# Rounded parts of the feed-forward weights: casting DMAs in place of GpSimd passes

**Profiler page.** One profiled execution on the slowest core, in us unless ns is written; L12 is line 12 of the kernel. 1 busy time (PEld: TensorE's weight loads), 2 busy tenths in 40 slices (PEclk: granted clock), 3 DMA queues, 4 the chain that ended last, 5 costly groups with the idle time before them and its releaser, 6 DMA issues.

```text
span 431.5 us, 6288 instructions
## 1 busy us (share of the span) xinstructions
PE 361.1 (84%) x2435; PEld 305.4 (71%) x2435; DVE 301.0 (70%) x491; ACT 146.8 (34%) x279; POOL 156.4 (36%) x79
## 2 busy tenths in 40 slices
PE   8892499899986939999706999887998988989896
PEld 7882246588986939987303569675898877978795
DVE  4689638986688697764203333878679899799866
ACT  6244010315221211219100011365545355544562
POOL 3339309010072492027930000326052835538200
PEclk9998557999998988999955555989698999899899
DMA  8801042220000031001005000000011202200001
GB/s 293 357 1 57 18 173 94 95 110 2 0 2 0 2 121 81 0 2 45 18 18 206 2 0 2 0 2 1 1 55 47 102 0 100 64 36 0 0 0 44
DMA packets 9245, 23.17 MB, mean 54 GB/s; under 512 B 4118, under 2 KB 6022, under 8 KB 7558
## 3 DMA queue, kind: packets, MB, share of 16 engines
q1 hardware_dynamic: 9222, 22.85, 14.5%
HBM read 21.48 MB, written 1.36 MB: 53 GB/s over the span
## 4 chain that ended last, share of the span: by engine, by line
PE 45%; DVE 33%; DMA 7%; issue 6%; ACT 4%; SPq 3%; POOL 2%; DVEq 0%; ACTq 0%; POOLq 0%
PE ps L454 42%; DVE hid_lo L1031 6%; DVE lin L1399 5%; DMA v<-values_by_rows 4%; DVE prod L1031 3%; DVE hid_hi L1311 3%; DVE vb L1031 3%; DMA a_raw<-in_att 2%; DVE qz_b L1031 2%; SPq L321 2%; DVE hid L1031 2%; DVE glu L1429 2%; PE ps L576 1%; ACT hid_hi L834 1%; POOL rstd L363 1%
## 5 line engine op out<-in xcount | busy, mean ns | idle before, releaser
L386 POOL TENSOR_TENSOR f<-f_raw,one 128x1538 fp32r<-128x1538 f32 (+2 forms) x20 | 53.5, 2674 | 122.9 <-PE ps L454 105.4
L454 PE MATMUL ps<-f,hid_hi 128*128 128x192 f32 (+1 forms) x480 | 64.7, 279 | 16.1 <-DVE hid_lo L1031 15.9
L454 PE MATMUL ps<-x_hi,f 128*128 128x296 f32 x288 | 70.6, 329 | 8.4 <-DVE glu L1429 8.3
L454 PEld LDWEIGHTS ps<-f,hid_hi 128*128 128x128 f32 (+1 forms) x480 | 58.7, 190 | 19.5 <-DVE hid_lo L1031 13.1
L454 PE MATMUL ps<-x_rest,f 128*128 128x296 f32 x288 | 65.9, 312 | 0.0
L388 POOL TENSOR_TENSOR f<-f_raw,f 128x1538 fp32r<-128x1538 f32 (+2 forms) x20 | 63.4, 3172 | 1.6
L1031 DVE TENSOR_TENSOR hid_lo<-hid,hid_hi 128x592 fp32r<-128x592 f32 (+1 forms) x49 | 53.2, 1089 | 6.7 <-ACT hid_hi L834 5.3
L454 PEld LDWEIGHTS ps<-x_hi,f 128*128 128x128 f32 x288 | 48.7, 203 | 12.7 <-DVE glu L1429 9.6
L454 PEld LDWEIGHTS ps<-x_rest,f 128*128 128x128 f32 x288 | 50.2, 202 | 0.0
L454 PE MATMUL ps<-x_lo,f 128*128 128x296 f32 x144 | 45.1, 313 | 0.0
L454 PE MATMUL ps<-kb_a,qz_a 128*111 128x296 f32 (+1 forms) x64 | 33.3, 613 | 13.9 <-DVE qz_a L1031 13.9
(11 more groups left out here) (150 smaller groups left out, 611.8 us busy)
## 6 DMA issues: line engine op xcount, KB each, us to landing
f_raw<-in_ffn SPq DMA_DIRECT2D x8, 1057.0 KB, 4.9
f_raw<-in_ffn SPq DMA_DIRECT2D x4, 1344.0 KB, 9.7
px_raw<-in_x SPq DMA_DIRECT2D x6, 296.0 KB, 5.4
a_raw<-in_att SPq DMA_DIRECT2D x1, 1152.0 KB, 8.3
v<-values_by_rows SPq DMA_DIRECT2D x6, 148.0 KB
values_by_rows<-v_rows SPq DMA_DIRECT2D x4, 192.0 KB, 2.0
a_raw<-in_att SPq DMA_DIRECT2D x1, 768.0 KB, 4.3
cl<-in_late SPq DMA_DIRECT2D x1, 624.0 KB, 12.2
```

What stands on the lines that cost most here:

```text
L386: pool.tensor_tensor(hi, raw, one[:, 0:1].broadcast_to(list(raw.shape)), ALU.mult).then_inc(hi_sem, 1)
L454: return pe.matmul(o, lhs, rhs, start=start, stop=stop, skip_group_check=True)
```

**Old kernel.**

- median of 3 runs: 432.34 us (431.49 to 436.96)
- profiled execution: 433.29 us, span in the trace 431.5 us
- granted TensorE clock, mean: 0.869
- busy: TensorE / VectorE / ScalarE / GpSimd: 84% / 70% / 34% / 36%
- 20 copies to `hi` (L386) on GpSimd: 53.5 us
- 20 subtractions to `lo` (L388) on GpSimd: 63.4 us
- DMA queues, share of 16 engines: 14.5%, all transfers of data from hardware queues
- TensorE idle ahead of its products: vb 18.2, hid_lo 15.9, qz_a 13.9, glu 8.3 us

**Reference program.**

```python
h = gelu(einsum('tc,ech->eth', xt, w1) + b1)          # layer 0: E=4, C=192, H=768
out_all = einsum('eth,ehc->etc', h, w2) + b2          # the token's expert is picked
...
h = _swiglu(einsum('th,ehf->tef', t, w1) + b1)        # layer 1: E=16, 192 -> 2*192
y = einsum('tei,eih->teh', h, w2) + b2
out = einsum('teh,te->th', y, full_w) * K             # the gates, 4 of 16 not zero
```

**Modification.** The `hi` part of the feed-forward weights is no longer written by a GpSimd pass from the raw buffer. A DMA of GpSimd's queue reads the same weights from DRAM a second time and casts float32 to float32r. GpSimd then waits for it and makes the subtraction, as before. In layer 0 the DMAs of experts 0 and 1 are both issued at the first one's turn. In layer 1 both DMAs of a pair, up and down, are issued ahead of the two subtractions. The semaphores of the copies go, and with them one signal of VectorE that nothing waits for.

```diff
+            def rounded0(e):
+                pool.dma_start(f0[:, e % 2, 0, :], ffn0[e], max_dma_last_dim=FFN0_N * 2).then_inc(hi_in[e % 2], 16)
+
+            def rest_of(raw, hi, lo, hi_sem, hi_count, lo_sem):
+                pool.wait_ge(hi_sem, hi_count)
+                pool.tensor_tensor(lo, raw, hi.bitcast(F32), ALU.subtract).then_inc(lo_sem, 1)
...
                 if e >= 2:
                     pool.wait_ge(down0_done, CHUNKS0 * (e - 1))
-                split(f0_raw[:, e % 2, :], f0[:, e % 2, 0, :], f0[:, e % 2, 1, :], f0_hi_ready, e + 1, f0_lo_ready)
+                if e != 1:
+                    rounded0(e)
+                if e == 0:
+                    rounded0(1)
+                rest_of(f0_raw[:, e % 2, :], f0[:, e % 2, 0, :], f0[:, e % 2, 1, :], hi_in[e % 2], 16 * (e // 2 + 1), f0_lo_ready)
...
                 if not first:
                     pool.wait_ge(lin_done, i * (2 * UNITS) + UNITS * (q - 1))
-                split(f1_raw[:, q, 0:UP1_N], up1[:, q, 0, :], up1[:, q, 1, :], up1_hi,
-                      q + 1 if first else i * 2 + (q + 1), up1_lo)
+                weights = ffn1[q] if first else ffn1[bass.ds(i * 2 + q, 1)].rearrange("a p c -> (a p) c")
+                pool.dma_start(up1[:, q, 0, :], weights[:, 0:UP1_N]).then_inc(hi_in[q], 16)
                 if not first:
                     pool.wait_ge(down1_done, i * (2 * UNITS) + UNITS * (q - 1))
-                split(f1_raw[:, q, UP1_N:], down1[:, q, 0, :], down1[:, q, 1, :], down1_hi,
-                      q + 1 if first else i * 2 + (q + 1), down1_lo)
+                pool.dma_start(down1[:, q, 0, :], weights[:, UP1_N:]).then_inc(down1_hi_in[q], 16)
+                count = 16 if first else i * 16 + 16
+                rest_of(f1_raw[:, q, 0:UP1_N], up1[:, q, 0, :], up1[:, q, 1, :], hi_in[q], HI_BEFORE_PAIRS + count, up1_lo)
+                rest_of(f1_raw[:, q, UP1_N:], down1[:, q, 0, :], down1[:, q, 1, :], down1_hi_in[q], count, down1_lo)
```

More of the change, by code:

```diff
@@ L256, in vit_tower @@
         f1_in = [sem(f"f1_in{i}") for i in range(2)]
+        hi_in = [sem(f"hi_in{i}") for i in range(2)]
+        down1_hi_in = [sem(f"down1_hi_in{i}") for i in range(2)]
         start_in, out_done = sem("start_in"), sem("out_done")
@@ L275, in vit_tower @@
                 "o_done", "div_ready", "o_ready", "ot_done", "ot_hi", "ot_lo", "proj_done")})
-        last_added = sem("last_added")
         rows_done, rows_ready = sem("rows_done"), sem("rows_ready")
@@ L279, in vit_tower @@
             sem(s) for s in ("gate0_done", "s0_raw", "s0_ready", "top0_ready", "pick0_ready", "left0_ready", "chosen_ready"))
-        f0_hi_ready, f0_lo_ready, up0_done, hid0_ready, hid0_hi_ready, hid0_lo_ready, down0_done, y0_added, b2_added = (
-            sem(s) for s in ("f0_hi_ready", "f0_lo_ready", "up0_done", "hid0_ready", "hid0_hi_ready",
+        f0_lo_ready, up0_done, hid0_ready, hid0_hi_ready, hid0_lo_ready, down0_done, y0_added, b2_added = (
+            sem(s) for s in ("f0_lo_ready", "up0_done", "hid0_ready", "hid0_hi_ready",
                              "hid0_lo_ready", "down0_done", "y0_added", "b2_added"))
@@ L286, in vit_tower @@
         gt_done, gt_hi, gt_lo, lin_b1_ready = sem("gt_done"), sem("gt_hi"), sem("gt_lo"), sem("lin_b1_ready")
-        up1_hi, up1_lo, down1_hi, down1_lo = sem("up1_hi"), sem("up1_lo"), sem("down1_hi"), sem("down1_lo")
+        up1_lo, down1_lo = sem("up1_lo"), sem("down1_lo")
         glu_done, lin_done, bc_done, bc_ready, glu_ready, lin_read, lin_ready, act1_ready, prod_ready, hid1_ready, hid1_hi_ready, hid1_lo_ready, down1_done = (
@@ L1333, in add_expert @@
                 dve.wait_ge(b2_added, TILES * e + t + 1)
-                dve.scalar_tensor_tensor(out=h[0:m, t, :], in0=token_out(t), scalar=chosen[0:m, t, e:e + 1],
-                                         in1=h[0:m, t, :], op0=mult, op1=add).then_inc(signal, 1)
+                added = dve.scalar_tensor_tensor(out=h[0:m, t, :], in0=token_out(t), scalar=chosen[0:m, t, e:e + 1],
+                                                 in1=h[0:m, t, :], op0=mult, op1=add)
+                if signal:
+                    added.then_inc(signal, 1)
             for u in range(EXPERTS0 * CHUNKS0):
@@ L1353, in add_last_expert @@
                     dve.wait_ge(sums_done, k + 1)
-                    add_expert(EXPERTS0 - 1, 2 * k, last_added)
+                    add_expert(EXPERTS0 - 1, 2 * k, None)
                     add_expert(EXPERTS0 - 1, 2 * k + 1, h_ready)
@@ L1490 @@
 GATE_ROWS = 32 + EXPERTS1
+HI_BEFORE_PAIRS = 16 * EXPERTS0 // 2
 def kernel(x, cls_tok, L0_tok_W_proj, L0_tok_b_proj, L0_attn_w_qkv, L0_attn_b_qkv, L0_attn_w_proj,
```

**Outcome.** Change in run time: +7.7%.

| | before | changed |
|---|---|---|
| median, 10 runs each | 436.77 us (429.61 to 442.33) | 466.62 us (461.77 to 476.61) |
| ratio | | 1.0775, 95% interval 1.0713 to 1.0837 |
| profiled execution / span | 433.29 / 431.5 us | 480.09 / 478.4 us |
| granted TensorE clock, mean | 0.869 | 0.795 |
| busy: TensorE / VectorE / ScalarE / GpSimd | 84 / 70 / 34 / 36% | 81 / 51 / 31 / 23% |

The change made the kernel slower by some 30 us. The ratio compares only the runs in the faster of the two states in which either kernel is seen to run, while the medians and ranges take all runs.

The account below looks back on a forecast made before the run. The prediction took TensorE to bound the second layer's pair loop. Its terms, 24 (stalls) - 4 (loop idle) - 6 (first attention) - 3 (expert changes) + 4 (second attention), gave +15 us on 432.3 us: 447 us, range 434 to 460 us.

Parts of the forecast that it names:

- a stall at each of pairs 2 to 7: Second layer's pair loop: TensorE sits through one DMA issue and one subtraction per pair, 4.0 us each, +24 us.
- +20 us for the pair loop: Second layer's pair loop: +24 us of stalls, less perhaps 4 us of TensorE idle already there.
- -6 for the first attention: First layer's attention: two GpSimd copies of 4.66 us, which hold VectorE up, go; credited 6 us.
- -3 for the first layer's experts: First layer's expert changes: two copies go, credited only 3 us; the DMA takes longer and the subtraction still follows.
- +4 for the second attention: Second attention: values' way back through DRAM shares DMA engines with two pairs of weights, +4 of a possible 9.8 us.
- idle time that the loop held: Second layer's pair loop: TensorE's existing idle takes perhaps 4 us of the stalls back.
- The way to the other side: VectorE gains the whole copy at all four experts (18.6 us) and hides most loop stalls: about 426 us.

**Why the prediction was right in direction and half the size.**

The main cause of the slowdown, from 436.77 to 466.62 us, is the place of one subtraction. Both DMAs of a pair are issued ahead of both subtractions, so the subtraction of the up weights slid behind a wait for TensorE's old down products, and TensorE needs the up weights right after those. With that one line put back ahead of the wait, and the casting DMAs kept, the kernel took 434.88 us. The kernel before with only this subtraction moved, and no casting DMA at all, took 463.13 us.

**Forecast: slower by 15 us, a stall at each of pairs 2 to 7. Right in kind.** The time of 466.62 us lies above the stated range of 434 to 460 us. The prediction put 4.0 us on each stall, 24 us in all; the changed kernel's chain shows 4.2 to 4.8 us each, about 27 us. By stages the forecast was +20 us for the pair loop, -6 for the first attention, -3 for the first layer's experts and +4 for the second attention. The traces give +23, +4 (TensorE's idle time alone, see below), -2 to -4 and +6.

**The step that failed: the first attention, -6 us forecast, +4 us or more measured.** The prediction credited 6 us for VectorE's held instruction there (one on the queries, which TensorE waits for) and charged nothing for the two weight DMAs that are now issued right beside the values' round trip through DRAM. It had charged that for the second attention (4 us forecast, some 6 us measured: 90.6 to 91.1 us in the three kernels with those DMAs beside the values, 84.1 to 87.1 us in the others) and did not carry it to the first. There the values' three reads went from 16.3 to 24.8 us from first issue to last. TensorE's wait for the queries fell from 13.9 to 3.4 us, but it now waits 16.0 us for the values, for which it had not waited there at all. Its idle time in the stage was 15.2 to 16.6 us in three traces where the program is the one before, 20.1 to 20.3 us in three with the DMAs beside the values, and 10.3 to 12.7 us in two where the DMAs were held until the values were back. So the credit was sound in itself, some 3 to 6 us, and the term that was left out took 8 to 10 us. Holding the early DMAs of both attentions until the values were back took 8.7 us off the changed kernel (457.92 us), and 12.9 us off the kernel whose subtraction was already put right (434.88 to 421.96 us; 7.0 us by the lowest runs).

The Trainium skill's page "DMA: Bandwidth & Descriptors", section "Queues, rings and completion order", says that each DMA engine takes turns between the queues it has work for; 16.3 to 24.8 us, and back to 16.3 when the weights waited, agrees with that.

**The loop: +20 us forecast, +23 us measured, by terms that were off both ways.** I took the pair loop to be bound by TensorE already, so the copies that go there were worth nothing, and 4 us came off the stalls for idle time that the loop held. In fact VectorE paced the loop before: its instructions made up some 55% of the chain there, and a GpSimd pass held one of them to its end (a clip of 0.46 us took 3.75 us beside a pass of 3.89 us). The kernel with casting DMAs in the loop alone, and the subtraction in its right place, took 423.17 us against 440.59 us; its loop fell from 149.0 to 130.5 us. So in that order the copies were worth some 19 us. The other way, the stalls cost more than their length. Over five turns of the changed loop the granted clock was 0.83, a mix of the 1.2 and 2.4 GHz levels, and a pair's 109 products took 16.8 to 21.1 us; with no stall it was 1.00 and 15.4 us. That is about 15 us that no term of mine held. Filling the stalls with idle products of TensorE brought the clock to 1.00 again, which ties it to the idling; that run gained no time, because its fill of some 6.5 us was longer than the stall. Altogether: +27 and +15 for the late subtraction, -19 for the copies, +23 us in the loop.

These parts do not simply add, though. With all copies kept and only the subtraction late, the loop grew by 16 us (149.0 to 164.9 us: 24 us of waits, partly in place of older idle time, and a clock of 0.88), and the casting DMAs added 7 us on top (171.8 us). The copies' gain is gone there, because VectorE no longer paces a loop with a stall at each pair: it was busy 80.5 of 90.0 us over five turns before, and 53.8 of 106.5 us with the late subtraction, copies and all. That +20 came so near to +23 is in part luck.

The Trainium skill's page "SBUF — State Buffer", section "Who interferes with whom", states that a VectorE instruction with two inputs in SBUF, or in a two-port mode, contends with a GpSimd one that reads SBUF, and that in the two-port case the one issued first blocks the other for its whole length. The trace agrees, 3.05 against 0.78 us for the first kind and 3.75 against 0.46 us for the clip, whose form the page counts among those that can enter such a mode.

**The 3 us for the copies at the changes of expert were right:** the stage of the first layer's experts fell by 2 to 4 us.

**The way to the other side named a wrong place.** It said that VectorE, freed of the passes, could bring 426 us, by the whole copy at the four experts of the first layer and by hiding most of the stalls in the loop. With the subtraction and the four early DMAs in better places the kernel did reach 421.96 us, ratio 0.9752 to its own before, but the gain came in the pair loop (149.0 to 129.4 us); the first layer's experts gave 4 us.

What stays open: why the granted clock of the first attention differs between traces in which that stage is the same. Where the program is the one before, TensorE was busy 58.8, 66.2 and 73.1 us there with the same products, at 0.80, 0.71 and 0.63, and with the early DMAs 63.2 to 74.9 us. So up to some 14 us either way in that stage cannot be put down to the change, and its idle time is the safer measure.

**What to carry to other kernels.**

When two steps that were issue, compute, wait, issue, compute become issue, wait, issue, compute, compute, look at who needs the first result: a producer that ran 16 us ahead can end up behind its own consumer. A GpSimd pass costs what it holds up on VectorE, and that counts most where VectorE paces the loop, even when TensorE looks 90% busy (81.7 of 90.0 us in the loop here). A transfer that is moved to an idle-looking stretch should be checked against small transfers on the chain in that stretch, and a stall of TensorE should be priced with the slower products behind it.

**What the runs showed of the hardware.**

- A casting DMA cost GpSimd 0.53 to 0.82 us to issue, and 1344 KB landed in a median 8.8 us, as fast as the plain one of the same size (9.2 us), both in the changed kernel:

```profile
f_raw<-in_ffn SPq DMA_DIRECT2D x4, 1344.0 KB, 9.2
f<-in_ffn POOLq DMA_DIRECT2D x4, 1344.0 KB, 8.8
```

- Six waits of 4.2 to 4.8 us in some 120 us went with a mean granted clock of 0.83 over the loop, though TensorE was otherwise busy without a break; without these waits, or with idle products in them, it was 1.00.
- One plain float32 product of 192 columns is two instructions in the trace; 20 of them took some 6.5 us at a granted clock of 1.00.
